# Reordering the steps of the batch pipeline: projections and products first, all attention steps last

## The diff under test

In slots 3 to 14 each engine's list is put in another order, and the last slot (15) gets a list of its own. TensorE now makes all projections and products first (pgv2, pgv3, theta, mt, pgv0, t1, transposed scores, wy0, wy1, pgv1, key, query) and then all attention steps, by key block, three for one half and three for the other, with the scores of the next batch after the second block. ScalarE takes over the rounding of x of the next batch from VectorE, VectorE rounds ctx after pgv3 and not at the slot's end, GpSimd splits ctx and x before it adds the outputs, and the DMA queue writes key and query before the row maxima. The number of matmuls and their shapes are unchanged. In the last three hunks, runs of removed lines are cut; they stand in the code above.

```diff
@@ -337,20 +337,29 @@
                 if at_most(s, B - 3):
                     sp.wait_ge(x1_saved, count(s, CK, CK))
                     load_x(s.plus(2))
+                if at_least(s, 3) and at_most(s, B - 2):
+                    write_kq(s)
+                    if is_static(s, LAST - 1):
+                        write_last_k()
+                    stack_kq(s)
+                    if is_static(s, LAST - 1):
+                        spread_last_k()
+                    stack_shift(s.plus(-1))
+                    store(s.plus(-2), 0)
+                    write_inverse(s.plus(-1))
+                    store(s.plus(-2), 1)
+                    spread_inverse(s.plus(-1))
+                    return
                 if at_least(s, 1) and not is_static(s, LAST):
                     stack_shift(s.plus(-1))
                 if at_least(s, 2):
                     store(s.plus(-2), 0)
                 if at_most(s, B - 2):
                     write_kq(s)
-                if is_static(s, LAST - 1):
-                    write_last_k()
                 if at_least(s, 1):
                     write_inverse(s.plus(-1))
                 if at_most(s, B - 2):
                     stack_kq(s)
-                if is_static(s, LAST - 1):
-                    spread_last_k()
                 if at_least(s, 1):
                     spread_inverse(s.plus(-1))
                 if at_least(s, 2):
@@ -403,15 +412,14 @@
             split_low(Batch(0, 1))
 
             def slot(s):
-                if is_static(s, 2):
+                if at_least(s, 3) and at_most(s, B - 3):
+                    split_low(s.plus(2))
+                if at_most(s, B - 2):
                     split_x(s.plus(1))
                 if at_least(s, 2):
                     add_out(s.plus(-2), 0)
-                if at_most(s, B - 2) and not is_static(s, 2):
-                    split_x(s.plus(1))
-                if at_least(s, 2):
                     add_out(s.plus(-2), 1)
-                if at_most(s, B - 3):
+                if at_most(s, 2) and isinstance(s.quad, int):
                     split_low(s.plus(2))
 
             def end():
@@ -432,6 +440,11 @@
             def split_high(b):
                 act.wait_ge(ctx_loaded[b.of4()], b.uses4() * 16)
                 nc.scalar.copy(ctx_h[b.of2()][:], ctx_sb[b.of4()][:]).then_inc(ctx_h_done, 1)
+
+            def split_x_high(a):
+                act.wait_ge(x_loaded[a.of2()], a.uses2() * 16)
+                act.wait_ge(theta_ready, count(a.plus(-1), 1, 1))
+                nc.scalar.copy(x_h[:], x_sb[a.of2()][:]).then_inc(x_h_done, 1)
 
             split_high(Batch(0, 0))
             act.wait_ge(pgv_loaded, 16)
@@ -560,52 +573,46 @@
                     save_q_high(s)
                     for j in range(NT):
                         exponential(b, j)
+                elif is_static(s, LAST):
+                    save_v_high(s, 2)
+                    save_v_high(s, 3)
+                    save_theta_high(s)
+                    save_mt(s)
+                    transposed_exponential(c, 0)
+                    save_t1_high(s)
+                    transposed_exponential(c, 1)
+                    save_pt_high(c, 0)
+                    transposed_exponential(c, 2)
+                    save_pt_high(c, 1)
+                    transposed_exponential(c, 3)
+                    save_pt_high(c, 2)
+                    save_pt_high(c, 3)
+                    save_q_high(s)
+                    for j in range(NT):
+                        exponential(b, j)
                 else:
                     save_v_high(s, 2)
                     save_v_high(s, 3)
...
+                    save_theta_high(s)
+                    save_mt(s)
+                    split_x_high(s.plus(1))
+                    save_v_high(s.plus(1), 0)
+                    save_t1_high(s)
+                    transposed_exponential(c, 0)
+                    save_pt_high(c, 0)
+                    transposed_exponential(c, 1)
                     save_pt_high(c, 1)
...
                     transposed_exponential(c, 2)
...
+                    save_v_high(s.plus(1), 1)
+                    save_pt_high(c, 2)
+                    save_k_high(s)
+                    save_q_high(s)
+                    if is_static(s, LAST - 1):
+                        save_last_k_high()
+                    transposed_exponential(c, 3)
+                    save_pt_high(c, 3)
+                    for j in range(NT):
+                        exponential(b, j)
 
             def end():
                 for i in range(NT):
@@ -756,7 +763,7 @@
 
                 dve.wait_ge(pv_ready, count(b, CK, c + 1))
 
-                if isinstance(b.quad, int) and at_least(b, 1):
+                if at_least(b, 1):
                     dve.wait_ge(out_saved, count(b.plus(-1), CK, c + 1))
                 if c == 0:
                     dve.wait_ge(inv_spread[b.of2()], b.uses2() * 16)
@@ -837,47 +844,46 @@
                     row_inverse(b)
                     scale_out(c, 1)
                     split_high(s.plus(2))
+                elif is_static(s, LAST):
+                    save_pgv(s, 2)
+                    save_pgv(s, 3)
+                    save_theta_low(s)
+                    save_t1_low(s)
+                    save_pt_low(c, 0)
+                    for h in range(CK):
+                        save_x1(s, h)
+                    save_pt_low(c, 1)
+                    row_max(b, range(2))
+                    save_pt_low(c, 2)
+                    row_max(b, range(2, NT))
+                    save_pt_low(c, 3)
+                    save_q_low(s)
+                    scale_out(c, 0)
+                    row_inverse(b)
+                    scale_out(c, 1)
                 else:
                     save_pgv(s, 2)
                     save_pgv(s, 3)
...
                     if at_most(s, B - 3):
                         split_high(s.plus(2))
+                    save_theta_low(s)
+                    save_pgv(s.plus(1), 0)
+                    save_t1_low(s)
+                    save_x1(s, 0)
+                    save_pt_low(c, 0)
+                    save_x1(s, 1)
+                    save_pt_low(c, 1)
+                    save_pgv(s.plus(1), 1)
+                    save_pt_low(c, 2)
+                    save_k_low(s)
+                    save_q_low(s)
+                    if is_static(s, LAST - 1):
+                        save_last_k_low()
+                    save_pt_low(c, 3)
+                    row_max(b, range(NT))
+                    scale_out(c, 0)
+                    scale_out(c, 1)
+                    row_inverse(b)
 
             def end():
                 b = Batch(0, LAST - 1)
@@ -1180,43 +1186,42 @@
                             attend(c, h, range(3 * i, 3 * i + 3))
                         if i == 1:
                             scores(b)
+                elif is_static(s, LAST):
+                    project_pgv(s, 2)
+                    project_pgv(s, 3)
+                    project_theta(s)
+                    product_mt(s)
+                    transposed_scores(c)
+                    product_t1(s)
+                    product_wy(s, 0)
+                    product_wy(s, 1)
+                    for h in range(CK):
+                        attend(c, h, range(0, 3))
+                    project_q(s)
+                    scores(b)
+                    for i in range(1, NT):
+                        for h in range(CK):
+                            attend(c, h, range(3 * i, 3 * i + 3))
                 else:
                     project_pgv(s, 2)
                     project_pgv(s, 3)
...
+                    project_theta(s)
+                    product_mt(s)
+                    project_pgv(s.plus(1), 0)
+                    product_t1(s)
+                    transposed_scores(c)
+                    product_wy(s, 0)
+                    product_wy(s, 1)
+                    project_pgv(s.plus(1), 1)
+                    project_k(s)
+                    project_q(s)
+                    if is_static(s, LAST - 1):
+                        project_last_k()
+                    for i in range(NT):
+                        for h in range(CK):
+                            attend(c, h, range(3 * i, 3 * i + 3))
+                        if i == 1:
+                            scores(b)
 
             def end():
                 last_scores()
```

## What the kernel has to compute

```python
g, phi = conv(g_w, g_b, ctx), conv(phi_w, phi_b, ctx)          # 128 x 512
theta = conv(theta_w, theta_b, x)                              # 128 x 512
W = einsum("bnc,bcm->bnm", theta.T, phi) / 512
wy = batch_norm(conv(w_w, w_b, einsum("bnm,bmc->bnc", W, g.T).T))
x1 = wy + x                                                    # 256 x 512
q, k, v = Wq @ x1 + bq, Wk @ ctx + bk, Wv @ ctx + bv           # q, k: 64 x 512, v: 256 x 512
out = v @ softmax(q.T @ k, axis=keys).T + x1
```

## Where the time went without the edit

| | |
|---|---|
| time, median of 3 | 314.87 us (314.86 to 315.01) |
| the profiled execution | 314.37 us, its span 312.2 us |
| TensorE matmuls (PE) | 305.8 us busy, 98% of the span, 1835 matmuls |
| VectorE (DVE) | 233.4 us, 75% |
| ScalarE (ACT) | 172.4 us, 55% |
| GpSimd (POOL) | 124.0 us, 40% |
| chain that ended last | PE 87%, DVE 5%, DMA 3%, ACT 2% |
| granted TensorE clock | 1.00 |

### Its profile

How to read it: one execution, slowest core, us unless ns; L and a number is a source line. 1 busy time by engine, 2 the same in 40 slices (tenths; PEclk the granted TensorE clock), 3 DMA queues, 4 the chain that set the end, 5 groups by cost and what they waited for, 6 DMA issues and landing times.

```text
span 312.2 us, 5428 instructions
## 1 busy us (share of the span) xinstructions
PE 305.8 (98%) x1835; PEld 242.1 (78%) x1835; DVE 233.4 (75%) x452; ACT 172.4 (55%) x405; POOL 124.0 (40%) x70
## 2 busy tenths in 40 slices
PE   8999999999999999999999999999999999999996
PEld 3778778778878788787888878888887888887685
DVE  6565876596787978778787877878788787866783
ACT  4734565554647645474664547465455755546560
POOL 2762330609054180824519072360906337060320
PEclk9999999999999999999999999999999999999999
DMA  7703235272534426363352634436253443227123
GB/s 265 274 20 115 87 103 153 68 232 90 187 110 131 150 72 196 117 173 122 112 177 70 186 110 142 154 93 210 68 185 112 126 150 105 80 84 184 38 69 134
DMA packets 32304, 40.99 MB, mean 131 GB/s; under 512 B 6702, under 2 KB 15406, under 8 KB 32284
## 3 DMA queue, kind: packets, MB, share of 16 engines
q1 hardware_dynamic: 32140, 40.73, 41.8%
q10 hardware_dynamic: 144, 0.01, 0.0%
HBM read 28.22 MB, written 12.51 MB: 130 GB/s over the span
## 4 chain that ended last, share of the span: by engine, by line
PE 87%; DVE 5%; DMA 3%; ACT 2%; SPq 1%; issue 1%; DVEq 0%
PE ring_ps L935 36%; PE pv_ps L1118 27%; PE ring_ps L943 5%; PE s_ps L1059 4%; PE s_ps L1070 4%; PE ring_ps L1023 4%; PE pv_ps L935 2%; PE ring_ps L1031 2%; PE s_ps L935 1%; DMA kq_dram<-kq_parts 1%; DVE x L752 1%; DMA kq_st<-kq_dram 1%; DVE shift L688 1%; ACT pt_h L491 1%; PE ring_ps L1102 1%
## 5 line engine op out<-in xcount | busy, mean ns | idle before, releaser
L389 POOL TENSOR_TENSOR out_sb<-scaled,x 128x512 f32<-128x512 f32 x30 | 48.3, 1613 | 156.6 <-DVE scaled L763 156.6
L477 ACT ACTIVATE probs<-s_ps,shift 128x512 f32<-128x512 f32 x60 | 41.1, 688 | 41.2 <-DVE shift L688 41.2
L472 ACT CAST v_h<-ring_ps 128x256 fp32r<-128x256 f32 x60 | 22.3, 372 | 64.9 <-PE ring_ps L935 64.9
L777 DVE TENSOR_TENSOR pt_l<-pt,pt_h 128x512 fp32r<-128x512 f32 x56 | 45.2, 811 | 17.2 <-ACT pt_h L491 17.2
L1118 PE MATMUL pv_ps<-pt_h,v_h 128*128 128x512 f32 x124 | 52.0, 419 | 0.3 <-ACT pt_h L495 0.3
L1118 PE MATMUL pv_ps<-pt_h,v_l 128*128 128x512 f32 x124 | 51.4, 415 | 0.0
L1118 PE MATMUL pv_ps<-pt_l,v_h 128*128 128x512 f32 x124 | 49.4, 399 | 0.4 <-DVE pt_l L777 0.4
L384 POOL TENSOR_TENSOR x_l<-x_sb,x_h 128x1024 fp32r<-128x1024 f32 x16 | 38.5, 2404 | 19.9 <-DVE x_h L629 17.1
L711 DVE TENSOR_TENSOR phig<-ring_ps,pack_a 128x256 f32<-128x256 f32 x60 | 25.3, 422 | 23.2 <-ACT v_h L472 23.2
L688 DVE TENSOR_REDUCE shift<-s_ps 128x1 fp32r<-128x512 f32 x60 | 37.3, 681 | 3.1 <-PE s_ps L1059 3.1
L935 PE MATMUL ring_ps<-pgv_wh,ctx_h 128*128 128x512 f32 x120 | 39.3, 409 | 0.1
(11 more groups left out here) (169 smaller groups left out, 501.7 us busy)
## 6 DMA issues: line engine op xcount, KB each, us to landing
ctx_sb<-ctx_dram SPq DMA_DIRECT2D x16, 512.0 KB, 4.8
x_sb<-x_dram SPq DMA_DIRECT2D x16, 512.0 KB, 3.6
out_dram<-out_sb SPq DMA_DIRECT2D x31, 256.0 KB, 2.1
kq_st<-kq_dram SPq DMA_DIRECT2D x45, 128.0 KB, 2.7
kq_dram<-kq_parts SPq DMA_DIRECT2D x60, 64.0 KB
inv_all<-inv_dram SPq DMA_DIRECT2D x15, 256.0 KB, 4.0
pgv_raw<-w_pgv_dram SPq DMA_DIRECT2D x1, 512.0 KB, 4.6
klast_all<-klast_dram SPq DMA_DIRECT2D x4, 128.0 KB, 3.2
```

Source lines behind the costliest of these rows:

```text
L389: nc.gpsimd.tensor_tensor(out_sb[b.of2()][:, c, :], scaled[:, c, :], x1[b.of4()][:, c, :], ALU.add).then_inc(out_saved, 1)
L472: nc.scalar.copy(v_h[a.of4()][:, j, :], bank(a, f"pgv{j}")[:, PG:]).then_inc(vh_saved, 1)
L477: nc.scalar.activation(probs[:, j, :], s_ps[j][:], ACT.Exp, bias=shift[:, j:j + 1].bitcast(F32), accum_out=rowsum[:, j:j + 1]).then_inc(ex ...
L777: nc.vector.tensor_tensor(pt_l[:, i, :], pt[:, i, :], pt_h[:, i, :].bitcast(F32), ALU.subtract).then_inc(ptl_saved, 1)
```

## Expected

It took TensorE, busy without a gap from slot 4 on, as the bound: twelve slots losing 1.1 us (13.2), less 0.4 in slot 3 and perhaps 0.2 in the last, make 12.6 us more, so 327.5 us, range 322.0 to 331.0.

## On the chip

The edit cost 45.7% of the run time.

| | before | after |
|---|---|---|
| time, median | 314.87 us | 459.71 us (456.65 to 459.88), ratio 1.457, 95% interval 1.454 to 1.460 |
| profiled execution, its span | 314.37 us, 312.2 us | 456.65 us, 454.9 us |
| TensorE matmuls, busy | 98% | 74% |
| mean granted TensorE clock | 1.00 | 0.869 |
| chain that ended last | PE 87%, DVE 5%, DMA 3% | PE 36%, DMA 35%, SPq 12%, DVE 10% |

The account below looks back on a forecast made before the run.

Parts of the forecast that it names:

- theta to pgv0: Ring bank 0, only mt between: pgv0 waits for theta_l, a stall of 0.65 to 0.9 us per slot, say 0.8.
- wy0 to pgv1: Second bank pair, only wy1 (0.70 us) between: TensorE waits another 0.3 us per slot for x1's first half.
- what wy0 waits for: In each changed slot: what wy0, key and theta wait for comes out about even with TensorE; no loss counted.
- what slot 3 and the last slot gave back: Gains set against the stalls: slot 3's wait for pt_l, 0.4 us, and in the last slot perhaps 0.2.
- The forecast for the twelve slots: Both bank stalls together: twelve slots at 1.1 us, 13.2 us.
- The other side: pgv0 and pgv1 find banks free, only slot 3's and last slot's waits vanish: 314.2 us; faster by over 0.2%: 0.03.

## Afterwards

### Why the prediction was wrong

**Main cause: a loop through the load of ctx, 118.6 of the 144.8 us.** The changed kernel took 459.7 us, 144.8 more than before. VectorE now rounds ctx of batch s + 2 ahead of theta_l (the low part of theta) of batch s, and works in order, so theta_l waits until that ctx has landed. Its load stands in the DMA queue's list behind all waits of the slot before: those for the writes to DRAM of key and query, of the row maxima and of the inverses. These in turn need key and query, which need x1 and so theta_l. The round took 30.3 us where a slot took 18.4. With the rounding (and GpSimd's split) back at the slot's end, the kernel took 342.7 us, 26.2 more than the kernel before in the same session and not 144.8. With the rounding and the split left in their new places but the load issued in the slot before, right behind the writes of key and query, it took 355.6 us, and ten of eleven long waits were gone. With the rounding alone moved in the kernel before, that kernel took 429.3 us in a single run, beside 316.5. So the loop is the cause, opening it at either end takes the loss away, and the place of the rounding is enough to close it. GpSimd's new order costs nothing visible: from slot 4 on a slot took 20.2 us with it and without it.

**Part of it came as clock.** VectorE waited 99.4 us for ctx and TensorE 102.4 us for theta_l. After each of the eleven gaps of 8.2 to 11.6 us TensorE ran at the lower level of its clock (1.2 GHz of 2.4): behind one of 9.56 us the mean granted clock was 0.55 over the next 5.0 us. There pgv0 took 2.90 us where it took 1.62 to 1.64 with the rounding back at the end, t1 0.85 where 0.43, the transposed scores 1.35 where 0.93. That is some 2.1 us a slot, by estimate 20 to 23 us of the 118.6; TensorE's waits for theta_l fell by 93 us, from 102.4 to the 9.2 that stayed with the rounding back. The Trainium skill, TensorE: Matmul & The Clock Gate, section HAM oscillation, tells of the same pattern: a wait for DMA in every tile puts the array back to half clock, and every tile starts cold. The trace agrees, with 0.83 to 0.84 as the mean granted clock of each of three slots in a row, though here the wait for the DMA is VectorE's and reaches TensorE through theta_l.

**The order of the DMA queue, 5.4 us.** With the rounding back, the last slot still waited 3.7 us for the row maxima, which the new order sends behind key and query, and ran its next matmuls at the lower clock. With the queue's list also put back, the kernel took 336.1 us, and the 26.2 us still lost beside the kernel before fell to 20.8. The two were measured in different sessions, so the 5.4 us are good to about 2 us; both traces reach the last slot's mt at the same time (302.30 and 302.27 us), so the difference lies behind it. The forecast had no such term. With the loop closed the new queue order was no cause but a relief: the old one in its place gave 483.1 us in a single run, against 459.7.

**Right in mechanism, too small: theta to pgv0, wy0 to pgv1.** The forecast said that pgv0 waits for theta_l by 0.8 us a slot and pgv1 for x1 by 0.3. With the loop and the queue's order out of the way (336.1 us), the first is 0.93 and the second 0.38. The forecast's own times (TensorE done with issuing mt at 79.7, pgv0 able to start at 80.6) gave 0.9 for the first, and it took 0.8.

**Wrong: what wy0 waits for was said to come out about even.** Between the transposed scores and wy0 0.33 us a slot are lost, as wy0 waits for the saving of pgv0, which the late pgv0 itself pushes back. Together a slot lost 1.7 to 1.8 us and not 1.1; twelve slots make about 21 us, close to the 20.8 that were left with both parts put back; what slot 3 and the last slot gave back can't be told apart in that. The forecast for the twelve slots was 13.2, and 12.6 with what those two were to give back. No run put other work back between these pairs of steps, so that they make up the 20.8 us rests on the timeline and on this sum, and is not shown by an experiment.

**The step that failed.** The prediction priced theta_l from the kernel before: it starts when ScalarE has rounded theta, at 79.72, and takes 0.75 us, so "pgv0 could start at about 80.6". It counted theta_l's duration and its own input, and put at nothing what the change set ahead of it in VectorE's list: the rounding of ctx, with its wait for the load. The runs showed 8.2 to 11.6 us of waiting for theta_l in eleven slots. The trace of the kernel before had the number. In the slot that began on TensorE at 92.3 us the load of ctx was issued at 99.37 and took 4.7 us to land, at 104.1, where theta_l came at about 98.1 (79.72 and one slot of 18.4; the trace has 98.16): six us late in the first round even if nothing else moved. At the slot's end, where ctx was rounded before, near 111, that landing had 7 us to spare. The Trainium skill, DMA: Bandwidth & Descriptors, says in the section Anatomy of one DMA — SWDGE (gpsimd) path that a DMA's semaphore wait happens on the issuing sequencer before dispatch, not in the DMA engine. The trace agrees: in the changed kernel one such load is issued at 127.05 us, behind the 3.25 us in which the list waits for the write of the inverses.

**The other side.** That banks would be free and the time 314.2 us was given a small chance, and with the place of ctx's rounding and split and the queue's list put back the kernel still took 336.1 us: that way was not open.

### What to carry to other kernels

Before pricing a moved step by its duration, find when its input arrives, and what in the same engine's list stands behind it: a step with 7 us of slack at the slot's end turned into a wait of 8 to 12 us one position ahead of something critical. Then follow that input back through the in-order list that issues it; if that list waits for anything that depends on the moved step, the moves close a loop, and the slot takes the length of the round, not of the work. In a kernel where TensorE has no gap, each pair of steps on one bank also needs as much other work between them as it takes to read the first one's result out of the bank, with latencies at both ends (here 1.82 us from the issue of mt to that of pgv0, with ScalarE and then VectorE reading the bank).

### What the runs showed of the hardware

- The same three-product projection, six matmuls of 128 x 512, took 2.90 us behind a gap of 9.56 us and 1.62 to 1.64 behind one of 0.76 us; gaps of 0.76 us left the granted clock at 1.00, in all twelve slots of the 336.1 us kernel. Behind the single gap of 3.73 us in the last slot of the 342.7 us kernel the mean granted clock was 0.62 over 9 us.
- VectorE's rounding of ctx (128 x 1024, both sides in SBUF) took 1.03 us on average in the kernel before, 0.69 in the loop of the changed one, and 1.27 in the changed kernel with the rounding back at the slot's end. pt_l took 811 ns in the kernel before and 684 in both others. GpSimd idled during the 0.69 us roundings and added outputs during the 1.28 us one (96.23, its addition from 95.67 to 98.67). That its overlap makes the difference was not tested.
